# Down weights of the sparse layer: 128 rows instead of 96 in their load and in on-chip memory

## The chip, the cores and the metric

One core of a Trainium2 chip runs the whole program. The metric is device time in microseconds (us) of one launch; lower is better. All numbers are float32. The engines are named as in the profile: PE (TensorE), PEld (its weight loads), DVE (VectorE), ACT (ScalarE), POOL (GpSimd), SP (SyncE, which here only issues DMAs and waits).

## The reference, cut to what matters

Six sublayers follow each other on x of 4 x 256 x 256 (1024 tokens of width 256), each added to x and normalised. The third, `_L0_ffn_ref`, is the sparse layer that the change touches: 64 experts, 6 per token, 48 slots per expert, hidden width 96.

```python
E, K, H, F = (64, 6, 256, 96)
CAP = 2 * (T * K // E)                      # T = 256, so 48
buf = jnp.zeros((E, CAP + 1, H), x.dtype).at[se, slot].set(x[tok])[:, :CAP]
h = jax.nn.silu(jnp.einsum('ech,ehf->ecf', buf, w_gate)) * jnp.einsum('ech,ehf->ecf', buf, w_up)
out = jnp.einsum('ecf,efh->ech', h, w_down)
gathered = out[se, jnp.minimum(pos, CAP - 1)] * valid.astype(x.dtype)[:, None]
y = jax.ops.segment_sum(gathered * w, tok, num_segments=Tn)
...
x = _layernorm(x + _L0_ffn_ref(x, ...), axis=-1)
```

`w_down` has the shape (64, 96, 256): for each expert 96 rows, one for each hidden unit.

## The kernel before

The program runs its sublayers in order: window attention, cross attention, the sparse layer, a delta-rule attention, a latent attention and a second mixture. Weights of later stages are loaded while earlier stages compute. All loads that matter here are issued by SP, one after the other; a wait on SP holds up every load behind it.

**The weights of the sparse layer.** The 64 experts are cut into 16 groups of four (`M_GROUPS4 = 16`, `M_Q = 4`). For each group there are two loads: gate and up weights together (`load_gate_up`, L753, tile `mw_gu`, 128 partitions of 6144 bytes) and down weights (`load_down`, L757, tile `mw_d`, 96 partitions of 4096 bytes: four experts of 256 float32 each). Both tiles are rings of eight groups (`M_RING = 8`), so group g + 8 goes where group g was.

**When they are loaded.** `Experts.prefetch`, issued at the end of the window attention, loads groups 0 to 3 of both kinds, alternating (`M_EARLY = 4`), behind eight writes of zeroes to the DRAM buffer `placed` (L771). At the start of the cross attention SP stores `latent` and then issues the down weights of groups 4 to 7 in a row, followed by three loads of 1 MB for the absorbed attention weights (L503). The gate and up weights of groups 4 to 7 come in the sparse stage as their buffer comes free. Groups 8 to 15 are streamed while the experts compute (L843 to 847):

```python
for g in range(M_RING, NG):
    sp.wait_ge(hidden, g - M_RING + 1)
    ew.load_gate_up(sp, g)
    sp.wait_ge(tails_done, (g - M_RING) // 2 + 1)
    ew.load_down(sp, g)
```

**The expert loop.** Two groups make a block of eight experts; there are eight blocks. POOL gathers the tokens of a block by three indirect DMAs (L1286) up to three blocks ahead, and scatters its results by three more (L1296) into `placed`. PE goes through a software pipeline: `turn` transposes the gathered tokens of a block (L923, L926), `hidden_of` multiplies them by gate and up weights (L940, waits for `gu_loaded`), `turn_product` transposes the product (L951), `down` multiplies by the down weights (L963, waits for `d_loaded`) and `down_tails` does the same for the slots above 32 of an expert (L972). The matmuls of L963 and L972 take the down weights as the moving operand, over 96 rows. ACT and DVE stand between these steps. When all scatters have landed, SP loads `placed` back (L854) and the rows are summed.

On the host, `kernel` lays the down weights out as (16, 96, 1024) in DRAM (L3443). This is not in the metric.

Of the kernel before, what the change touches and what calls it, by code (L numbers as in the profile page):

```python
# [26 lines left out]
P = 128  # L27
BATCH, SEQ, DIM, CTX = 4, 256, 256, 64
# [9 lines left out]
M_E, M_K, M_F, M_GROUPS, M_KG, M_SCALE = 64, 6, 96, 8, 4, 2.5  # L38
# [60 lines left out]
class Env:  # L99

    def __init__(self, nc, ctx, at):
        self.nc, self.at = nc, at
        self.x = ctx.enter_context(nc.sbuf_tensor("x", [P, TILES, DIM], F32))
        self.xT = ctx.enter_context(nc.sbuf_tensor("xT", [P, KC, TOKENS], F32))
        self.const = ctx.enter_context(nc.sbuf_tensor("const", [P, sum(n for _, n in at.values())], F32))
# [20 lines left out]
def tools(nc, ctx, tag):  # L127

    own = []

    def clear():
        nc.clear_and_free_semaphores(own)
        nc.all_engine_barrier()  # L133

    ctx.callback(clear)

    def sb(name, shape, dt=F32):
        return ctx.enter_context(nc.sbuf_tensor(f"{tag}_{name}", shape, dt))

    def ps(name, shape, dt=F32):  # L140
        return ctx.enter_context(nc.psum_tensor(f"{tag}_{name}", shape, dt))

    def sem(name):
        own.append(nc.alloc_semaphore(f"{tag}_{name}"))
        return own[-1]
    return sb, ps, sem
# [572 lines left out]
M_Q, M_GROUPS4, M_RING = 4, 16, 8  # L719
M_HEAD, M_TAIL = 32, M_CAP - 32  # L720
# [10 lines left out]
class Experts:  # L731
# [3 lines left out]
    def __init__(self, nc, ctx, a, x_rows, placed):  # L735
        sb, _, sem = tools(nc, ctx, "mw")
        self.a, self.x_rows, self.placed = a, x_rows, placed
        self.w_gu = sb("gu", [P, M_RING, M_Q, 2, KC * M_F])
        self.w_d = sb("d", [M_F, M_RING, M_Q, DIM])
        self.rows = sb("rows", [P, M_TILES, DIM])  # L740
        self.wr, self.bias = sb("wr", [P, KC, M_E]), sb("bias", [P, M_E])
        self.wsg, self.wsu, self.wsd = sb("wsg", [P, KC, M_F]), sb("wsu", [P, KC, M_F]), sb("wsd", [M_F, DIM])
        self.router_loaded, self.shared_loaded, self.cleared, self.filled, self.kept = (
            sem(n) for n in ("router_loaded", "shared_loaded", "cleared", "filled", "kept"))
        held, late = self.rows[:].rearrange("p n c -> p (n c)"), self.w_gu[:, M_EARLY:M_RING, :, :, :].rearrange("p r q u f -> p (r q u f)")
        self.pair_w = [held[:, W_SIZE * n:W_SIZE * n + W_SIZE] for n in range(3)] + [late[:, W_SIZE * n:W_SIZE * n + W_SIZE] for n in range(3)]
        self.pairs_loaded = sem("pairs_loaded")
        self.k_cos, self.k_sin, self.kT = (late[:, TOKENS * n:TOKENS * n + TOKENS] for n in range(3))
        self.gu_loaded, self.d_loaded = ([sem(f"{n}{s}") for s in range(M_RING)] for n in ("gu_loaded", "d_loaded"))
# [27 lines left out]
def routed_experts(nc, env, ew, first, lf, latent_w, pairs):  # L777
# [7 lines left out]
    with ExitStack() as ctx:  # L785
        sb, ps, sem = tools(nc, ctx, "me")
# [18 lines left out]
        headT, tailT = sb("headT", [M_F, 2, 4, M_HEAD]), sb("tailT", [M_F, 2, 2, 2, 4 * M_TAIL])  # L805
        op, hp, tp, ht = ps("op", [P, 2, 512]), ps("hp", [P, 2, 512]), ps("tp", [P, 2, 512]), ps("ht", [P, 2, 512])
# [26 lines left out]
        with nc.Block() as block:  # L833
# [24 lines left out]
            def _(pe):  # L858
                pe.wait_ge(ew.router_loaded, 32)
                for t in range(TILES):  # L860
                    for k in range(KC):
                        mm = pe.matmul(op[:, 0, M_E * t:M_E * t + M_E], env.xT[:, k, P * t:P * t + P], ew.wr[:, k, :], start=(k == 0), stop=(k == KC - 1))
                mm.then_inc(routed, 1)
                pe.wait_ge(ew.shared_loaded, 48)
                for w, bank, s in ((ew.wsg, tp, gate_done), (ew.wsu, ht, up_done)):
                    for c in range(2):
                        for k in range(KC):
                            mm = pe.matmul(bank[0:M_F, c, :], w[:, k, :], env.xT[:, k, 512 * c:512 * c + 512], start=(k == 0), stop=(k == KC - 1))
# [31 lines left out]
                for t in range(TILES):  # L900
                    mm = pe.matmul(hp[M_E * (t // 4):M_E * (t // 4) + M_E, 0, P * (t % 4):P * (t % 4) + P], key[:, t, :], env.c("ident"), start=True, stop=True)
# [52 lines left out]
                def down(g):  # L954
                    s, h = g % M_RING, g % 2
                    pe.wait_ge(prod_copied, 2 * g + 2)
                    pe.wait_ge(ew.d_loaded[s], 16 * (g // M_RING) + 16)
                    if g == 0:
                        pe.wait_ge(put_ready, 1)
                    else:  # L960
                        pe.wait_ge(heads_kept, g)
                    for e in range(4):
                        mm = pe.matmul(op[M_HEAD * e:M_HEAD * e + M_HEAD, 0, DIM * h:DIM * h + DIM], headT[:, h, e, :], ew.w_d[:, s, e, :], start=True, stop=True)  # L963
                    mm.then_inc(heads_done, 1)

                def down_tails(b):
                    if b:
                        pe.wait_ge(tails_kept, b)
                    for e in range(2):
                        for at in range(4):  # L970
                            s, h = (2 * b + at // 2) % M_RING, at // 2
                            mm = pe.matmul(op[M_HEAD * at:M_HEAD * at + M_HEAD, 1, 0:DIM], tailT[:, b % 2, h, at % 2, M_HEAD * e:M_HEAD * e + M_HEAD],  # L972
                                           ew.w_d[:, s, 2 * (at % 2) + e, :], start=(e == 0), stop=(e == 1))
                    mm.then_inc(tails_done, 1)

                for i in range(NG + 3):
                    if i < NG and i % 2 == 0:
                        turn(i // 2)
                    if 1 <= i < NG + 1:
                        hidden_of(i - 1)  # L980
                    if 2 <= i < NG + 2:
                        turn_product(i - 2)
                    if i >= 3:
                        down(i - 3)
                        if i % 2 == 0:
                            down_tails((i - 4) // 2)
# [2433 lines left out]
def four_experts(w):  # L3420

    return w.reshape(M_GROUPS4, M_Q, w.shape[1], w.shape[2]).transpose(0, 2, 1, 3)
# [31 lines left out]
```

## Time and profile before

| | us |
|---|---|
| median of 3 runs | 1402.69 (1398.36 to 1403.57) |
| the profiled execution, time | 1398.35 |
| the profiled execution, span from the first to the last instruction | 1396.3 |
| of that, PE busy | 1269.1 (91%) |
| DVE busy / ACT busy / POOL busy | 814.1 / 547.2 / 523.1 |
| sum of down weight bytes loaded | 16 x 384 KB |
| all DMA traffic | 106.57 MB |

How to read it: the profile is of one execution. The span is cut by the sublayers, and every sublayer has its own limit, so the share of a busy engine over the whole says little about one of them. "DMA share" is the mean busy share of the 16 DMA engines in a stretch; it can go a little over 1 since packets overlap. "GB/s" is what they moved in it. Both together tell whether transfers are few (low share) or slow (high share, low GB/s).

### The profile page before, as it was taken

To read this page: it belongs to the slowest core of one execution; us is meant where nothing else is said; L and a number is where in the kernel's file an instruction comes from. 1 tells how busy PE (TensorE), PEld (TensorE's weight loads), DVE (VectorE), ACT (ScalarE), POOL (GpSimd) and SP (SyncE) were. 2 spreads that over 40 slices of the span, in tenths; PEclk is the share of its full clock that TensorE was granted. 3 is DMA by queue.
4 is the path that set the end of the run, shared out by engine and by line. 5 is a ranking of instruction groups with operands and counts; after the bars stand their busy time and mean duration, and the time that the engine had idled before them with its cause. 6 is when DMAs were issued, how large, how long until landed. Compare 5 with 4: busy or idle time off the path is not lost. (4 is left out here: it accounts for less than half of the span.)

```text
span 1396.3 us, 25099 instructions
## 1 busy us (share of the span) xinstructions
PE 1269.1 (91%) x9172; PEld 836.1 (60%) x9172; DVE 814.1 (58%) x1826; ACT 547.2 (39%) x1273; POOL 523.1 (37%) x597
## 2 busy tenths in 40 slices
PE   7999999947886787999999887899999989899998
PEld 4868778736445444677767676355555555344487
DVE  5464655556345565767766424487777774733253
ACT  4554637133123676667676331134443351000010
POOL 3453626532661467567567201322222201600010
PEclk9999999959998798999999867899999999999999
DMA  3010028533966202122121210100001206642100
GB/s 133 24 38 15 23 89 298 176 153 135 304 205 197 80 12 41 26 40 40 25 43 22 34 29 1 65 18 22 21 22 35 59 1 178 186 131 71 32 8 23
DMA packets 144167, 106.57 MB, mean 76 GB/s; under 512 B 87872, under 2 KB 130088, under 8 KB 142912
## 3 DMA queue, kind: packets, MB, share of 16 engines
q1 hardware_dynamic: 135904, 88.31, 22.0%
q0 software_dynamic: 4496, 13.33, 3.2%
q10 hardware_dynamic: 3664, 3.55, 0.8%
q8 instruction: 66, 1.08, 0.3%
q14 instruction: 37, 0.30, 0.1%
HBM read 84.16 MB, written 22.35 MB: 76 GB/s over the span
## 5 line engine op out<-in xcount | busy, mean ns | idle before, releaser
L2825 PE MATMUL la_banks<-la_xe,la_f_w 128*128 128x512 f32 x348 | 151.4, 593 | 3.8 <-DVE la_xe L3203 3.8
L2184 DVE SCALAR_TENSOR_TENSOR dh_front<-dh_pj,df_conv,dh_front 128x510 f32<-128x510 f32 x144 | 107.4, 746 | 75.7 <-ACT dh_front L1923 71.8
L3366 POOL TENSOR_TENSOR la_area<-la_area 128x512 f32<-128x512 f32 x48 | 60.3, 1277 | 174.0 <-DVE la_area L3046 153.6
L2825 PEld LDWEIGHTS la_banks<-la_xe,la_f_w 128*128 128x128 f32 x348 | 65.4, 190 | 83.9 <-issue 83.8
L346 POOL TENSOR_TENSOR wa_qkT<-lf_area 128x512 f32<-128x512 f32 x40 | 50.8, 1270 | 97.1 <-DVE lf_area L318 97.1
L3203 DVE TENSOR_TENSOR la_xe<-xT,la_area 128x1024 f32<-128x1024 f32 x29 | 52.8, 1837 | 55.3 <-PE la_banks L2825 48.2
L2943 ACT ACTIVATE la_area<-la_banks,la_nmax 128x256 f32<-128x256 f32 x128 | 58.9, 474 | 58.6 <-DVE la_nmax L3055 58.6
L350 POOL TENSOR_TENSOR mw_gu<-mw_gu,const 128x384 f32<-128x384 f32 x64 | 63.7, 1000 | 29.9 <-ACT mw_gu L381 29.9
L3386 POOL TENSOR_TENSOR la_o_rstd<-la_o_var,la_minus_half 128x1 f32<-128x1 f32 x8 | 6.4, 803 | 164.3 <-DVE la_o_var L3265 164.3
L2951 ACT COPY la_area<-la_banks 128x512 f32<-128x512 f32 x64 | 37.5, 589 | 56.3 <-PE la_banks L2674 56.0
L273 PE MATMUL wa_po<-wa_wo,mw_rows 128*128 128x256 f32 x256 | 56.6, 379 | 0.0
L2878 PE MATMUL la_banks<-la_y,la_area 128*128 128x256 f32 x256 | 56.2, 379 | 0.0
L3055 DVE TENSOR_REDUCE la_nmax<-la_banks 128x4 f32<-128x1024 f32 x32 | 39.1, 1222 | 26.9 <-PE la_banks L2660 26.7
L2878 PEld LDWEIGHTS la_banks<-la_y,la_area 128*128 128x128 f32 x256 | 48.4, 190 | 6.9 <-issue 0.5
L1637 PE MATMUL dh_pj<-xT,df_w 128*128 128x512 f32 x96 | 49.5, 642 | 3.1 <-PEq L133 3.1
L273 PEld LDWEIGHTS wa_po<-wa_wo,mw_rows 128*128 128x128 f32 x256 | 48.0, 190 | 6.2
L3066 DVE TENSOR_SCALAR la_area<-la_area,la_rec 128x256 f32<-128x256 f32 x128 | 50.3, 454 | 1.1
L1637 PE MATMUL dh_pj<-xT,dh_w 128*128 128x512 f32 x96 | 49.4, 641 | 0.0
L2627 PE MATMUL la_banks<-xT,lf_area 128*128 128x512 f32 x96 | 47.1, 634 | 2.5 <-PEq L133 2.5
L318 DVE TENSOR_TENSOR lf_area<-wa_swap,const 128x512 f32<-128x512 f32 x40 | 48.4, 1210 | 0.0
L2627 PE MATMUL la_banks<-xT,la_area 128*128 128x512 f32 x96 | 44.8, 602 | 0.0
L2674 PEld LDWEIGHTS la_banks<-const,la_area 128*128 128x128 f32 x256 | 28.6, 141 | 25.2 <-issue 22.6
(621 smaller groups left out, 3076.1 us busy)
## 6 DMA issues: line engine op xcount, KB each, us to landing
mw_gu<-in_L_ffn_gate_up SPq DMA_DIRECT2D x16, 768.0 KB
placed<-mw_rows SPq DMA_DIRECT2D x8, 768.0 KB, 10.0
mw_d<-in_L_ffn_down SPq DMA_DIRECT2D x16, 384.0 KB
mw_rows<-placed SPq DMA_DIRECT2D x8, 768.0 KB, 6.2
la_area<-w_table POOLq DMA_DIRECT2D x6, 1024.0 KB, 11.6
pairs<-me_picked SPq DMA_DIRECT2D x7, 704.0 KB
la_f_w<-in_L_ffn_q_proj SPq DMA_DIRECT2D x32, 128.0 KB, 2.3
la_f_w<-in_L_ffn_k_proj SPq DMA_DIRECT2D x32, 128.0 KB, 2.5
```

Of the source, the lines that this page charges most:

```text
L273: mm = pe.matmul(po[:, (t + 1) % 2, 0:DIM], encT[:, i, P * t:P * t + P], wos[:, i, :], start=(i == 0), stop=(i == A_G - 1))
L346: pool.tensor_tensor(qkT[:, m, 512 * c:512 * c + 512], t_cos[:, n % 2, :], t_sin[:, n % 2, :], ALU.add).then_inc(rotated, 1)
L350: pool.tensor_tensor(masked[:, u % 3, :], probs[:, u % 2, :], env.c("a_mask"), ALU.mult).then_inc(mask_done, 1)
L1637: mm = pe.matmul(pj[:, n % 2, :], w[a % 2][:, m, k, :], env.xT[:, k, 512 * s:512 * s + 512], start=(k == 0), stop=(k == KC - 1))
L2184: dve.scalar_tensor_tensor(dst, src[:, :, 0:SEQ - j], conv[:, a, m, D_CONV - 1 - j:D_CONV - j], dst, ALU.mult, ALU.add).then_inc(tapped, 1)
L2627: mm = pe.matmul(qb[:, n, :], wabs[i % 2][:, k, n, :], env.xT[:, k, 512 * c:512 * c + 512], start=(k == 0), stop=(k == KC - 1))
L2825: mm = pe.matmul(acc[c][m], f_w[n % SLOTS][:, m, k, :], xe[(n - U) % RING][:, k, :], start=first and k == 0, stop=last and k == KC - 1)
L2878: mm = pe.matmul(o_acc[t % 4], ae[t % RING][:, x, :], f_wo[:, x, :], start=(x == 0), stop=(x == F_E - 1))
L2943: ins = act.activation(e[:, u % 2, a, n, :], sc[bank(j, b)][:, a, n, :], ACT.Exp, bias=nmax[:, a, t:t + 1], accum_out=total[:, a, t:t + 1])
L3066: ins = dve.tensor_scalar(en[:, u % 2, a, n, :], e[:, u % 2, a, n, :], rec[:, a, 2 * b + n:2 * b + n + 1], None, ALU.mult)
L3203: dve.tensor_tensor(xe[(n - U) % RING][:], env.xT[:, :, HALF * c:HALF * c + HALF], wb[c][:, x:x + 1, :].to_broadcast([P, KC, HALF]), ALU.m ...
L3366: pool.tensor_tensor(qrot[:, c, n, :], prod[:, c, 2 * n, :], prod[:, c, 2 * n + 1, :], ALU.add).then_inc(rotated, 1)
```

## The change

The down weights get 128 rows in DRAM, rows 96 to 127 being zero, and the tile in on-chip memory gets 128 partitions; each of the 16 loads then moves 128 rows of 4096 bytes, 512 KB instead of 384 KB. The matmuls read the first 96 partitions of the tile, as before. Nothing else is touched: order of issue, waits and rings stay.

```diff
-        self.w_d = sb("d", [M_F, M_RING, M_Q, DIM])
+        self.w_d = sb("d", [P, M_RING, M_Q, DIM])
...
-                        mm = pe.matmul(op[M_HEAD * e:M_HEAD * e + M_HEAD, 0, DIM * h:DIM * h + DIM], headT[:, h, e, :], ew.w_d[:, s, e, :], start=True, stop=True)
+                        mm = pe.matmul(op[M_HEAD * e:M_HEAD * e + M_HEAD, 0, DIM * h:DIM * h + DIM], headT[:, h, e, :], ew.w_d[0:M_F, s, e, :], start=True, stop=True)
...
-                                           ew.w_d[:, s, 2 * (at % 2) + e, :], start=(e == 0), stop=(e == 1))
+                                           ew.w_d[0:M_F, s, 2 * (at % 2) + e, :], start=(e == 0), stop=(e == 1))
...
-        "L0_ffn_down": four_experts(given.pop("L0_ffn_w_down")).reshape(M_GROUPS4, M_F, -1),
+        "L0_ffn_down": np.pad(four_experts(given.pop("L0_ffn_w_down")).reshape(M_GROUPS4, M_F, -1), ((0, 0), (0, P - M_F), (0, 0))),
```

## Rows read from the trace of the kernel before

**Rows 1.** The page: the span, and part 1, busy time by engine.

```profile
span 1396.3 us, 25099 instructions
PE 1269.1 (91%) x9172; PEld 836.1 (60%) x9172; DVE 814.1 (58%) x1826; ACT 547.2 (39%) x1273; POOL 523.1 (37%) x597
```

**Rows 2.** The page, part 6: DMA issues of both weights, KB of each.

```profile
mw_gu<-in_L_ffn_gate_up SPq DMA_DIRECT2D x16, 768.0 KB
mw_d<-in_L_ffn_down SPq DMA_DIRECT2D x16, 384.0 KB
```

**Rows 3.** The tile mw_d: readers; ns min/median/max, first and last start.

```profile
L963 PE MATMUL me_op<-mw_d,me_headT x128: 377/379/404, 363.7 to 416.1; 96*32 96x256 f32 x128
```

**Rows 4.** The timeline of SP: start, us, issue.

```profile
213.24 1.14 SPq L753 DMA_DIRECT2D mw_gu<-in_L_ffn_gate_up  x1
214.42 1.14 SPq L757 DMA_DIRECT2D mw_d<-in_L_ffn_down  x1
...
261.04 2.24 SPq L757 DMA_DIRECT2D mw_d<-in_L_ffn_down  x4
...
275.36 1.28 SPq L503 DMA_DIRECT2D mw_gu<-in_L_xattn_pairs  x3
...
369.16 0.33 SPq L757 DMA_DIRECT2D mw_d<-in_L_ffn_down  x1
...
398.82 0.43 SPq L753 DMA_DIRECT2D mw_gu<-in_L_ffn_gate_up  x1
399.30 1.57 SPq L757 DMA_DIRECT2D mw_d<-in_L_ffn_down  x1
```

**Rows 5.** Windows over all engines; the last columns are PE clock, DMA share, GB/s.

```profile
350.00:420.00 70.00, 59.17 (x598) 33.06 (x594) 28.96 (x96) 15.60 (x48) 43.16 (x43) 0.95 0.80 251
```

**Rows 6.** Windows where the DMA queues are full, and the one after.

```profile
261.60:262.60 1.00, 0.99 (x3) 0.11 (x1) 0.27 (x2) 0.68 (x1) 1.00 (x2) 1.00 1.13 401
262.60:268.60 6.00, 5.24 (x30) 4.56 (x31) 4.12 (x10) 2.44 (x4) 1.31 (x2) 0.72 1.02 279
269.60:275.00 5.40, 5.40 (x31) 4.12 (x29) 3.85 (x14) 0.00 (x0) 0.53 (x1) 1.00 1.01 416
222.00:238.00 16.00, 16.00 (x126) 15.44 (x125) 6.54 (x22) 12.74 (x25) 10.37 (x12) 1.00 1.01 306
358.50:369.10 10.60, 9.28 (x102) 5.85 (x102) 5.14 (x19) 2.06 (x6) 5.30 (x6) 0.98 0.94 287
371.40:398.20 26.80, 23.59 (x226) 12.34 (x222) 11.06 (x36) 4.33 (x13) 18.23 (x18) 1.00 1.00 310
405.00:420.00 15.00, 12.44 (x152) 6.79 (x151) 6.30 (x23) 4.65 (x15) 8.84 (x9) 1.00 0.18 62
```

**Rows 7.** The timeline of PE in the expert loop: L923 opens a block.

```profile
364.92 0.74 PE L923 MATMUL me_tp<-const,mw_rows 128*128 128x128 f32 x4 [0.58 <-DMA mw_rows<-x_rows,me_take]
...
371.37 0.74 PE L923 MATMUL me_tp<-const,mw_rows 128*128 128x128 f32 x4
...
379.79 0.75 PE L923 MATMUL me_tp<-const,mw_rows 128*128 128x128 f32 x4
...
389.26 0.75 PE L923 MATMUL me_tp<-const,mw_rows 128*128 128x128 f32 x4
...
398.24 0.74 PE L923 MATMUL me_tp<-const,mw_rows 128*128 128x128 f32 x4
...
404.69 0.75 PE L923 MATMUL me_tp<-const,mw_rows 128*128 128x128 f32 x4
...
411.14 1.51 PE L940 MATMUL me_hp<-mw_gu,lf_area 128*48 128x192 f32 x16
...
415.89 0.64 PE L963 MATMUL me_op<-mw_d,me_headT 96*32 96x256 f32 x8 [0.58 <-DVE me_tailT L1195]
```

**Rows 8.** Who PE's L940 waited for, 350 to 422: total, times, longest.

```profile
PEld me_hp L940 <- issue: 9.2, 16, 1.2
```

## The prediction

> **What bounds the kernel now.** The page first: PE is busy 1269.1 of 1396.3 us [rows 1], so the program as a whole is PE's, and a change that leaves PE's instructions alone can only act where PE stands still. The down weights are 16 loads of 384 KB beside 16 of 768 KB [rows 2], and the list for their tile names the first reader at 363.7 us [rows 3]; everything before that is prefetch. So I read the windows of the sparse stage next: from 350 to 420 PE is busy 59.17 of 70 us with the DMA engines at a share of 0.80 [rows 5]. Then the timeline of PE inside it. A block of two groups, from one L923 to the next, takes 6.45 us from 364.92, then 8.42, 9.47 and 8.98 us, and 6.45 again from 398.24 [rows 7]. The three slow blocks hold 1.97 + 3.02 + 2.53 = 7.5 us over the pace of their neighbours. In that stretch, 371.4 to 398.2, the DMA share is 1.00; from 405 on it is 0.18 [rows 6]. What PE waits for there is not a weight load: no wait in the view names one, and the largest entry of the hidden matmuls is 9.2 us put down to "issue", in pieces of at most 1.2 us between matmuls of one group [rows 8]. I read this as PE short of its own instructions while the DMA engines are full, which is an inference: the view gives no releaser. It fixes where the change can act: through how long the queues stay full, not through the moment when a weight lands.
>
> **The change part by part.**
>
> The matmuls: their operands are the first 96 partitions either way, the same 96x256 form at 379 ns [rows 3]. Cost 0.
>
> Issue on SP: in the stretch where SP is held back, a 96-row and a 128-row load took 1.14 us each [rows 4]; the row count does not show in the issue. Cost 0.
>
> The transfers. Here I bound from both sides, since no down load of 128 rows is in the trace. Four down loads run almost alone from 262.6 to 268.6: share 1.02, yet only 279 GB/s [rows 6]. Just before, the 128-row store of `latent`, also 4096 bytes a row, ran at 401 GB/s, and just behind, 128-row loads ran at 416 with a share of 1.01 [rows 6]. The engines are busy in all three; with 96 rows they move a third less. A down load now costs 393,216 B / 279 GB/s = 1.41 us of full queues. With 128 rows it is 524,288 B, at 416 GB/s 1.26 us, at 401 GB/s 1.31 us: the larger load is cheaper by 0.10 to 0.15 us. That is the low bound of the gain. The high bound comes from the stretch where gate/up and down loads alternate, 222 to 238: share 1.01, 306 GB/s [rows 6], so a pair of 1,179,648 B takes 3.86 us; at 416 GB/s a pair of 1,310,720 B takes 3.15 us, 0.71 us less. There the slow down load seems to hold the other one up too. The bound on the loss is that the rate does not move with the rows: 131,072 more bytes a load at the 306 to 310 GB/s of the mixed stretches [rows 6], 0.42 to 0.43 us.
>
> Against the change speaks a rule of the Trainium skill, DMA: Bandwidth & Descriptors, section "Anatomy of one DMA": a transfer costs about 2.0 us plus its bytes over 436e3, whatever its rows (fitted there for the GpSimd path). By it a load gets 0.30 us dearer and eight of them 2.4 us, where the rows above give a gain. The windows disagree with a price by bytes alone: 279 against 416 GB/s at the same share.
>
> Where it counts: the eight early down loads are hidden. Groups 0 to 3 are issued from 214.42 and read from 363.7 on; groups 4 to 7 are issued at 261.04, and behind them SP has the 1 MB loads, of which the second three wait until 275.36 for PE's side [rows 3, 4], so some us more or less in front of them change nothing. Without that cover the loss bound is 4 x 0.43 = 1.7 us. Of the eight streamed loads none lands late: the last gate/up load is issued at 398.82 and used at 411.14, the last down load at 399.30 and used at 415.89 [rows 4, 7]; over 12 and over 16 us are room for less than 1 us of change each. Nobody waits longer for a weight.
>
> What is left is the time that the queues are full beside the expert loop. Eight pairs take 8 x 3.86 = 30.8 us of it now; with the change the low bound takes off 8 x 0.10 = 0.8 us (3%), the high bound 8 x 0.71 = 5.7 us (18%). I take the 18%, since the stage issues gate/up and down loads in turn as the stretch from 222 does; but it applies to the 7.5 us of PE's excess alone, which gives 0.18 x 7.5 = 1.4 us. By the low bound it is 0.2 us. I do not go higher, because the stretch 358.5 to 369.1, in which no down load is issued until its end, also has a share of 0.94 with only 287 GB/s [rows 4, 6]: the indirect gathers and stores slow the queues too. When the stage ends 1.4 us earlier, what follows it moves up as a whole; the clock is at 1.00 in the slow blocks [rows 6], so nothing is owed to it.
>
> **The sum.** 1398.35 - 1.4 = 1396.95 us against the profiled execution. That one is 4.3 us below the median of the three runs, so for the median: 1402.69 - 1.4 = 1401.3 us. A measurement of this kernel can tell about 0.5%, 7.0 us, from no change; the forecast is far inside.
>
> **The rivals.**
>
> Nothing moves: 1402.7 us. The full queues come from the gathers and from gate/up loads, or PE's excess has another source than the queues. For it speaks the 287 GB/s without down loads; against it that the blocks are back at 6.45 us as the queue empties. The Trainium skill has a rule that leads here, SBUF — State Buffer, section "Door 1: The DMA port swizzle": partitions n and n + 32 share a port, so 96 rows already give half of the ports as many rows as 128 would. By it the 128-row load takes as long as the 96-row one and gains nothing.
>
> The rate stays and the bytes count (the slower one): the 279 GB/s belong to reading this array, not to the 96 rows. Place: the full queues from 369.16 to about 405. Price: 8 x 131,072 B / 306 GB/s = 3.4 us more of them. PE then spends 3.4 us more in the slow regime, in which a block loses about 2.5 of 9 us: 0.9 us, 1403.6 us; if all 3.4 us reach the end, 1406.1 us. It decides as soon as the four lone loads run below 279 x 128/96 = 372 GB/s. The Trainium skill's price by bytes, cited above, points the same way. Against it: the 401 GB/s of the neighbour with the same row size.
>
> All of the excess goes: 1402.7 - 7.5 = 1395.2 us. If the uneven loads are what starves PE, the three slow blocks fall to 6.45 us. For it: the excess lies where down loads stream. Against it: queues that are still full for 25 us of the 30.8.
>
> The change does not do what it says: the load could still be cut into the same pieces and pad rows in extra ones. Then its share of engines shows it; the price is that of the slower case.
>
> **How the numbers follow.** Chances: a gain of 0.2 to about 3 us 0.55, nothing moves 0.20, the slower one 0.13, all of the excess 0.12. The likeliest gives 1401.3. The range reaches from the full excess, 1395.2, to the full price of the bytes, 1406.1; the three runs of before alone cover 5.2 us of it. Beyond 7.0 us lies only the upper end of the last case, helped by a low set of runs: faster 0.07. Nothing in the slower case reaches 7.0 us without a new wait, for which I leave 0.04. No change that can be told: 0.89.
>
> **What would show it.** The four lone down loads near 262 us should move 2.1 MB in about 5.2 us at 400 GB/s or more, where they now take 6; the alternating stretch from 222 should end about 2.8 us earlier; all traffic should grow by 16 x 131,072 B = 2.1 MB. In the expert loop the sum of the three slow blocks should fall from 26.9 us to about 25.4, the fast ones stay at 6.45, and no wait should name the weights. The forecast is wrong if the lone loads stay near 279 GB/s, if a slow block follows 398, or if PE's excess goes altogether. If the loads speed up and the blocks do not move, the fault is in the link from full queues to PE's "issue" time.

## The result, and the profile after

The changed kernel takes 1396.86 us, median of 16 runs (1394.0 to 1401.16), against 1402.03 us for the kernel before in as many runs of the same series. The ratio is 0.9968 with a 95% interval of 0.9955 to 0.9982: by it 4.5 us faster, between 2.5 and 6.3 (the two medians lie 5.2 us apart). That is under the 0.5% set for "no change" and three times the 1.4 us forecast.

The page of the changed kernel, its span, part 1 and two rows of part 6 (the last number there is the median from issue to landing), against [rows 1, 2]:

```profile
span 1394.9 us, 25099 instructions
...
PE 1266.9 (91%) x9172; PEld 835.3 (60%) x9172; DVE 812.9 (58%) x1826; ACT 548.4 (39%) x1273; POOL 526.0 (38%) x597
...
mw_gu<-in_L_ffn_gate_up SPq DMA_DIRECT2D x16, 768.0 KB, 12.5
mw_d<-in_L_ffn_down SPq DMA_DIRECT2D x16, 512.0 KB, 10.1
```

The counts of instructions are the same and the busy times nearly so. What is new is 16 x 128 KB of traffic (108.67 MB in all, 106.57 before, so the 2.1 MB forecast), and it is faster. The two executions shown here differ by only 1.4 us (1398.35 and 1396.95), far less than the medians do. One execution each was therefore not enough to find the place, and I took two more profiles of the kernel before (1399.36 and 1400.91 us, called the second and third below) and one more of the changed kernel (1399.96 us).

Two views carry the reading. The first is the DMA view of the stretch 372 to 400 us, in which the streamed loads run beside the expert loop: packets and rate, then one row for each kind of issue, with the median from issue to landing. The changed kernel:

```profile
DMA packets 2771, 10.73 MB, mean 383 GB/s; under 512 B 591, under 2 KB 593, under 8 KB 2766
...
mw_gu<-in_L_ffn_gate_up SPq DMA_DIRECT2D x6, 768.0 KB, 12.0
mw_d<-in_L_ffn_down SPq DMA_DIRECT2D x7, 512.0 KB, 10.1
...
mw_rows<-x_rows,me_take POOLq DMA_INDIRECT x9, 6.1
```

The kernel before, third profile, same stretch:

```profile
DMA packets 2098, 7.74 MB, mean 277 GB/s; under 512 B 541, under 2 KB 543, under 8 KB 2093
...
mw_gu<-in_L_ffn_gate_up SPq DMA_DIRECT2D x5, 768.0 KB, 21.1
mw_d<-in_L_ffn_down SPq DMA_DIRECT2D x6, 384.0 KB, 19.4
...
mw_rows<-x_rows,me_take POOLq DMA_INDIRECT x9, 8.6
```

The queues are full in both (share 1.01 and 1.02), yet 383 GB/s stand against 277. The third profile is the lowest of its kernel: the first moved 307 and the second 288 GB/s in this stretch; the changed kernel's second moved 381. What the change does not touch lands sooner too: a gate/up load in 12.0 us (both profiles of the changed kernel) instead of 19.8 and 21.1 (second and third of before), a gather in 6.1 and 6.8 instead of 8.7 and 8.6.

The second view is PE's timeline where L923 opens a block, as in [rows 7]. Changed kernel:

```profile
366.70 0.74 PE L923 MATMUL me_tp<-const,mw_rows 128*128 128x128 f32 x4 [0.21 <-DMA mw_rows<-x_rows,me_take]
...
373.71 0.75 PE L923 MATMUL me_tp<-const,mw_rows 128*128 128x128 f32 x4
...
380.16 0.74 PE L923 MATMUL me_tp<-const,mw_rows 128*128 128x128 f32 x4
...
386.61 0.74 PE L923 MATMUL me_tp<-const,mw_rows 128*128 128x128 f32 x4
...
393.95 0.74 PE L923 MATMUL me_tp<-const,mw_rows 128*128 128x128 f32 x4 [0.83 <-DMA mw_rows<-x_rows,me_take]
...
402.01 1.13 PE L923 MATMUL me_tp<-const,mw_rows 128*128 128x128 f32 x4 [1.55 <-DMA mw_rows<-x_rows,me_take]
```

Kernel before, third profile, the last three blocks and the gate/up matmuls of the last group; the last line is the same matmuls in the second profile:

```profile
383.08 0.74 PE L923 MATMUL me_tp<-const,mw_rows 128*128 128x128 f32 x4
...
392.28 0.94 PE L923 MATMUL me_tp<-const,mw_rows 128*128 128x128 f32 x4 [2.68 <-DMA mw_rows<-x_rows,me_take]
...
401.83 0.75 PE L923 MATMUL me_tp<-const,mw_rows 128*128 128x128 f32 x4 [1.45 <-DMA mw_rows<-x_rows,me_take]
...
411.66 1.51 PE L940 MATMUL me_hp<-mw_gu,lf_area 128*48 128x192 f32 x16 [1.74 <-issue]
...
411.81 1.51 PE L940 MATMUL me_hp<-mw_gu,lf_area 128*48 128x192 f32 x16 [1.13 <-issue]
```

In both kernels the last two steps from one L923 to the next are the slowest shown: 7.34 and 8.06 us after, 9.20 and 9.55 before. PE waits there for gathers by name. The second profile of before shows the same (9.30 and 9.12). The three slow blocks of [rows 7], stretched in the middle of a group by "issue", did not come back in any other profile. That first trace also lacks most of the landing records of these loads, so its page part 6 has no landing times [rows 2]. Whether its recording also disturbed the execution is open.

The last rows are the other half. They read "issue", that is, no releaser is shown, but the landing records of that trace give one: the last gate/up load, issued at 387.70 us, landed at 411.6, 23.9 us later, and L940 starts at 411.66. In the second profile it landed at 411.8, and L940 starts at 411.81. In the changed kernel the last one was issued at 391.2, landed at 403.3 and is read at 410.0.

These waits together, for gathers in the last two steps and for the last gate/up load, come to 4.9 and 5.9 us in the second and third profile of before (3.81 + 1.13, 4.13 + 1.74). In the changed kernel they come to 2.4 and 3.2 us, gathers alone, which is 2.6 us less on average.

The length of the loop, from its first L923 to the first load of `placed` (L854), holds all of this in one number, worked out from the timelines:

| | loop, us, each profile | mean |
|---|---|---|
| streamed loads of 96 rows (before x3, and two experiments below) | 68.9, 67.0, 69.2, 65.7, 70.6 | 68.3 |
| streamed loads of 128 rows (after x2, and one experiment below) | 65.1, 67.0, 65.5 | 65.9 |

The difference is 2.4 us, just short of the interval above (2.5 to 6.3), and the two rows overlap. The rest of the 4.5 us has no place that these profiles can show. Other stretches vary by 1 us and more within one kernel, the delta-rule stage most (442 to 448 us). One of them goes against the change: from the store of `latent` to SP's next store (L506) it takes 32.0 to 32.1 us at a mean granted clock of 0.76, or 33.3 us at 0.72. All six profiles of kernels that stream 128 rows, those of the experiments included, have the longer form, and only one of the seven others has it (the second of before). Why is not shown.

### The profile page after: what moved, and what is told of

It reads as the page before. It is cut to its first block and busy times, and to the rows that moved or that the text cites. A ratio compares the mean times of both kernels' runs of the same rounds, so it can differ in the third digit from the quotient of the medians.

```text
span 1394.9 us, 25099 instructions
## 1 busy us (share of the span) xinstructions
PE 1266.9 (91%) x9172; PEld 835.3 (60%) x9172; DVE 812.9 (58%) x1826; ACT 548.4 (39%) x1273; POOL 526.0 (38%) x597
## 2 busy tenths in 40 slices
DMA packets 144679, 108.67 MB, mean 78 GB/s; under 512 B 87872, under 2 KB 130088, under 8 KB 143424
## 5 line engine op out<-in xcount | busy, mean ns | idle before, releaser
L2674 PEld LDWEIGHTS la_banks<-const,la_area 128*128 128x128 f32 x256 | 28.6, 141 | 25.2 <-issue 22.7
```

The lines of the kernel that those rows point to most:

```text
L2674: mm = pe.transpose(tr[turn_bank(j, a)][:, P * (2 * l + n):P * (2 * l + n) + P], en[:, u % 2, a, n, P * l:P * l + P], env.c("ident"))
```

## The experiments

**What a load costs by itself.** SP issues nine sets of eight loads of 4096 bytes a row, each set once the one before has landed; the sets differ in rows and in the partitions they go to.

```diff
+for n in range(N):
+    sp.dma_start(t[0:128, n, :], w[n]).then_inc(landed[0], 16)
+sp.wait_ge(landed[0], 16 * N)
+for n in range(N):
+    sp.dma_start(t[0:96, n, :], w[n, 0:96]).then_inc(landed[1], 16)
+sp.wait_ge(landed[1], 16 * N)
...
+for n in range(N):
+    sp.dma_start(t[32:96, n, :], w[n, 0:64]).then_inc(landed[4], 16)
```

> A probe that computes nothing of the sublayers: SP alone issues nine sets of eight loads of 4096-byte rows, each set after the last has landed; it copies x to the output. Sets in order: 128 rows; 96 rows to partitions 0 to 95; 96 rows to 32 to 127; 64 rows to 0 to 63; to 32 to 95; to 64 to 127; 32 rows to 0 to 31; then 96 (from 0) and 128 again. 
The timeline of SP in this kernel; L18, L21, ... are the nine sets, and a set lasts from its start to the next one's:

```profile
5.75 3.75 SPq L18 DMA_DIRECT2D t<-in_w  x8
19.09 3.64 SPq L21 DMA_DIRECT2D t<-in_w  x8
33.12 3.78 SPq L24 DMA_DIRECT2D t<-in_w  x8
46.80 5.02 SPq L27 DMA_DIRECT2D t<-in_w  x8
59.06 5.00 SPq L30 DMA_DIRECT2D t<-in_w  x8
68.58 4.96 SPq L33 DMA_DIRECT2D t<-in_w  x8
80.57 3.56 SPq L36 DMA_DIRECT2D t<-in_w  x8
87.17 3.59 SPq L39 DMA_DIRECT2D t<-in_w  x8
101.55 3.78 SPq L42 DMA_DIRECT2D t<-in_w  x8
115.06 0.35 SPq L44 DMA_DIRECT2D out_x<-xs  x1
```

| rows, partitions | us for eight loads |
|---|---|
| 128, all | 13.34, and 13.51 again |
| 96, 0 to 95 | 14.03, and 14.38 again |
| 96, 32 to 127 | 13.68 |
| 64, 0 to 63 / 64 to 127 / 32 to 95 | 12.26 / 11.99 / 9.52 |
| 32, 0 to 31 | 6.60 |

Eight loads of 96 rows are no shorter than eight of 128; 64 rows in 32 to 95 are 2.5 to 2.7 us shorter than the same 64 in either half, though not as short as expected. It is one execution, in which the sets taken twice differ by 0.17 and 0.35 us. Neither a price by bytes nor one by rows can give these numbers; where the rows lie on the partitions counts. The Trainium skill has a rule of this kind, SBUF — State Buffer, section "Door 1: The DMA port swizzle": within 0 to 63, and within 64 to 127, partitions 32 apart share a port, so that 0 to 95 fill half of the ports and half-fill the others. The order of these sets agrees with it. The size agrees only in part: by the rule 32 to 95 would take as long as 0 to 31, and 0 to 63 as long as all 128, and they took 9.52 against 6.60 and 12.26 against 13.34 us.

**Which of the loads matters, and whether it is the source or the target.** Three kernels have 128 rows in only part: in the eight streamed loads, in the eight early ones, or in DRAM alone (all loads 96 rows).

```diff
 def load_down(self, sp, g):
     s = g % M_RING
+    n = P if g >= M_RING else M_F
-    sp.dma_start(self.w_d[:, s, :, :].rearrange("p q n -> p (q n)"), self.a["L0_ffn_down"][g]).then_inc(self.d_loaded[s], 16)
+    sp.dma_start(self.w_d[0:n, s, :, :].rearrange("p q n -> p (q n)"), self.a["L0_ffn_down"][g, 0:n]).then_inc(self.d_loaded[s], 16)
```

That is the first; the second has `n = M_F if g >= M_RING else P`, the third `n = M_F`.

> As the changed kernel, but only the streamed down loads, groups 8 to 15, move 128 rows; groups 0 to 7 move 96 into the same tile. Theory A (full queues beside the expert loop starve PE, and 128 rows empty them sooner): the whole gain, a ratio of about 0.997 to the kernel before (4 to 5 us). Rival E (the gain comes from the early loads, beside the attention stages): a ratio of 1.000.

> The counterpart: only groups 0 to 7 move 128 rows, the streamed groups 96. Theory A: 1.000 (within 0.1%), the three slow blocks of the expert loop are as before, some 27 us in all. Rival E: 0.997.

> The array in DRAM has 128 rows a group as in the changed kernel, but all 16 loads move its first 96 rows alone into partitions 0 to 95. Theory A: as before, 1.000. Rival F (the rate follows from where the groups lie in DRAM, 512 KB apart instead of 384): 0.997, and lone loads near 262 us at 400 GB/s.

Against the kernel before on the same chip (1399.37 us): streamed loads only 1396.13, ratio 0.9979 [0.9963, 0.9995]; early loads only 1399.3, 1.0000 [0.9985, 1.0015]; source only 1398.82, 0.9992 [0.9975, 1.0009]. Of the three only the streamed loads differ from no change, so the gain sits there; the early loads and the padded layout in DRAM give nothing that can be told, in intervals that would still allow a gain of 2.1 and 3.5 us. The three loops are among those of the table above: 65.5, 65.7 and 70.6 us. The 65.7 of the early-only kernel is the misfit: its last blocks are still slow (7.98 and 9.08 us), so one profile ranks kernels no better than that.

**How much the streamed down loads cost at all.** The kernel below leaves these eight out, so it computes with other weights; the second profile of the kernel before was taken with it, on the same chip.

```diff
-                    ew.load_down(sp, g)
+                    if g < 0:
+                        ew.load_down(sp, g)
...
-                    pe.wait_ge(ew.d_loaded[s], 16 * (g // M_RING) + 16)
+                    pe.wait_ge(ew.d_loaded[s], 16)
```

> Leaves out the eight streamed down loads, so groups 8 to 15 multiply by the down weights of groups 0 to 7; all else is as before. It gives the floor: all that these loads cost the expert loop in any form. Theory A2: the stretch from the first L923 to L854 falls to about 63 to 65 us, not lower, since POOL issues its 48 gathers and scatters one after the other at 1.3 us each; time 1394 to 1397 us. Theory G (the streamed down loads cost nothing, the difference is in the run): 69 us and 1399 us as before.

> The kernel before once more, for a second profile of the same program. The stretch from the first L923 to the first L854 took 68.9 us in the profile of before and 65.1 in that of the changed kernel; two kernels that stream 96 rows took 65.7 and 70.6 and had no slow block by issue. Theory A1 (the 8.4 to 9.5 us blocks by issue are what 96 rows cost): three slow blocks again, about 69 us. Theory A2 (the cost is in gathers that land late while the queues are full, and varies from one execution to the next): 65 to 71 us, blocks 6 and 7 waiting for gathers, issue waits that come and go.

Without these loads: 1391.86 us, 0.9945 [0.9925, 0.9966], loop 61.8 us, less than the 63 that I held to be the floor. In 372 to 400 the DMA share falls to 0.74, gathers land in 4.2 us and gate/up loads in 5.0 (medians). So the streamed down loads cost the kernel before about 7.7 us (0.55% of 1399.45; 4.8 to 10.5 by the interval), and making them a third larger gives back 2.5 to 6.3 of it.

**What holds the loop after the change.** There the last gate/up load has 6.7 us of room (403.3 to 410.0), and PE's longest named waits are for gathers. POOL issues them in the order three gathers, three scatters, back to back, each about 1.0 us and 0.3 us of gap, some 1.5 to 1.8 us. Six times 1.3 is 7.8 us a block where PE needs 6.45; in the changed kernel a round of six took 9.71 us (its gathers begin at 373.84, 383.55 and 393.26). If that is what is left, gathers issued earlier should remove it; only the depth changes:

```diff
-M_AHEAD = 3
+M_AHEAD = 6
```

I ran depths 4, 6 and 8 with 128 rows, and 6 with 96 rows.

> The changed kernel with M_AHEAD = 4 instead of 3: POOL issues the gathers of one block more before the first scatter. Theory A2 (after the change the expert loop is held by gathers that POOL issues late, behind scatters): the waits at blocks 6 and 7 (0.8 and 1.6 us) shrink, the stretch falls from 65.1 to 62 to 64 us, ratio to the kernel before 0.995 to 0.997. Theory H (the gathers wait for the full queues and not for POOL): the same 65 us, 0.997.

> The same with M_AHEAD = 6. Theory A2: no wait for a gather after the first three blocks, 60 to 63 us, ratio 0.994 to 0.996; beyond some number the scatters come late instead, which would show as a longer tail from the last L923 to L854 (19.0 us in the changed kernel). Theory H: as before, or worse, as more gathers stand in the full queues at once.

> The changed kernel with M_AHEAD = 8, so that all 24 gathers are issued before the first scatter. A2: the same as M_AHEAD = 6 to 0.1%, ratio 0.993 to 0.995, since PE waits for no gather after the second block there already. If the scatters come too late, a longer tail than 17.4 us and 0.996 or above.

> The kernel before, all down loads with 96 rows, but M_AHEAD = 6. So far: gathers of blocks 5 to 7 land 8.4 to 8.7 us after their issue where 96 rows are streamed and 6.1 to 6.7 us with 128 rows, and PE waits for them at blocks 6 and 7. Theory A2 (late gathers are the one channel by which the rows cost time): with the gathers issued early the rows no longer matter, blocks of 6.45 us, 61 to 63 us from the first L923 to L854, a ratio of 0.993 to 0.996 as with 128 rows (0.9937). Rival I (the full queues cost PE or the scatters something else as well): 64 us or more, 0.997 or above.

| rows, depth | us | ratio to before, 95% | loop, us |
|---|---|---|---|
| 128, 4 | 1395.36 | 0.9961 [0.9946, 0.9977] | 61.9 |
| 128, 6 | 1392.19 | 0.9937 [0.9921, 0.9953] | 61.3 |
| 128, 8 | 1394.8 | 0.9959 [0.9941, 0.9977] | 62.5 |
| 96, 6 | 1403.51 | 1.0023 [1.0008, 1.0038] | 69.0 |

With 128 rows and depth 6 the blocks run at 6.45 us from the third on. This is the version that beats both kernels: some 8.8 us under the one before. On the chip that depths 4 and 6 share, all six runs of depth 6 (1388.92 to 1393.02) lie below the median of depth 4, though the two intervals touch; depth 8, on another chip, is not told apart from 4 and missed the ratio I expected (0.993 to 0.995). With 96 rows the same edit costs time, and that fell against my expectation that gathers are the only way by which the loads act. The timeline of PE and the DMA view of 372 to 400, 96 rows at depth 6:

```profile
392.59 0.74 PE L923 MATMUL me_tp<-const,mw_rows 128*128 128x128 f32 x4
...
399.04 0.74 PE L923 MATMUL me_tp<-const,mw_rows 128*128 128x128 f32 x4
...
405.68 1.51 PE L940 MATMUL me_hp<-mw_gu,lf_area 128*48 128x192 f32 x16 [1.03 <-issue]
...
410.24 2.63 PE L940 MATMUL me_hp<-mw_gu,lf_area 128*48 128x192 f32 x16 [2.16 <-issue]
```

```profile
DMA packets 2306, 8.12 MB, mean 290 GB/s; under 512 B 667, under 2 KB 672, under 8 KB 2302
...
mw_gu<-in_L_ffn_gate_up SPq DMA_DIRECT2D x6, 768.0 KB, 16.8
mw_d<-in_L_ffn_down SPq DMA_DIRECT2D x6, 384.0 KB, 15.7
```

No block waits for a gather from 373 on, and the blocks are at 6.45 us to 399. Then the gate/up loads of the last three groups land at 401.3, 405.6 and 410.2, and L940 reads them at 401.4, 405.7 and 410.2. From the last L923 to L854 it takes 23.8 us, where 17.4 is what the three kernels of 128 rows show. With 128 rows at depth 6 the same three land at 398.5, 401.6 and 405.2, 1.6, 1.7 and 0.5 us ahead of their readers, and the queues empty sooner. Windows of 404 to 412, columns as in [rows 5], 96 rows and then 128:

```profile
404.00:412.00 8.00, 4.81 (x51) 3.12 (x45) 1.97 (x7) 1.30 (x4) 2.95 (x3) 0.90 0.68 202
```

```profile
404.00:412.00 8.00, 7.42 (x99) 3.80 (x95) 3.28 (x14) 2.54 (x8) 4.81 (x6) 1.00 0.17 63
```

So there are two limits one behind the other: gathers, and behind them the gate/up weights of the last groups. The 128 rows move both. With 96 rows the late weights explain why the loop is no shorter (69.0 us), not why the kernel is 0.23% slower: the profile is of its fastest run, 1397.53 us. Between the two kernels of depth 6 they are worth 0.86% (1.0023 - 0.9937, on two chips).

**The same kernels again**, the changed one and the one before, one more profile of each:

> The changed kernel once more, for a second profile. A2: 65 to 66 us from the first L923 to L854 (65.1 in the first), gathers of blocks 5 to 7 landing in 6 to 7 us (6.1), waits for them at blocks 6 and 7. If the difference of the two first profiles was chance: 67 to 70 us.

> The kernel before a third time. A2: 66 to 70 us from the first L923 to L854, gathers of blocks 5 to 7 landing in 8 to 9 us, and waits for them rather than blocks stretched by issue, which only the first profile of this program showed. Theory A1: three blocks of 8 to 9.5 us by issue as in the first profile.

Loops of 67.0 and 69.2 us; gathers of the last blocks land in 6.8 and 8.6 us, streamed gate/up loads in 12.0 and 21.1 (medians of 372 to 400). The 67.0 is what I had expected if the difference of the first two loops was chance, so by its length alone the loop does not decide. In the changed kernel's second profile the last two steps take 6.92 and 9.35 us, so one block can still be as slow as before. It is the landing times that separate the kernels cleanly: gathers of that stretch land in 8.4 to 8.7 us (median) in the four profiles that stream 96 rows at depth 3 and show landings, and in 6.1 to 6.8 in the three that stream 128.

## Why the prediction was right, and where it was wrong

The time lies in the range, which was wide (1395.2 to 1406.1), and the direction was right. The gain itself is 4.5 us and not 1.4, and 1396.86 us is nearer to the rival "all of the excess goes" (1395.2) than to the forecast (1401.3). The prediction had the cause half right: full queues that empty faster with 128 rows. The way from there to PE it had wrong, and that the sum still stayed below what can be told was in part luck. Of its signs, the traffic and the alternating stretch came as forecast; the lone loads did not speed up to 400 GB/s, and the three blocks of [rows 7] fell to 20.2 us together, not 25.4, with slow ones behind them.

**PE short of its own instructions.** Not borne out. The 9.2 us of [rows 8] are idle time of PEld, the weight loads, not of PE. PE's own line in the same view, 350 to 422, is

```profile
PE me_hp L940 <- issue: 2.8, 7, 0.8
```

No other profile shows the three stretched blocks. What PE waits for in the others is gathers and, in three of the other four with 96 rows at depth 3, the last gate/up load (0.3 to 1.7 us).

**Matmuls and issue, cost 0.** Held. In the experiment by itself eight loads of 128 rows took 3.75 and 3.78 us to issue, eight of 96 rows 3.64, 3.78 and 3.59.

**The pair of alternating loads, 3.86 to 3.15 us.** Held. Down loads of groups 0 to 3 land at 228.7, 231.8, 235.0 and 238.0 us in the changed kernel, 9.3 / 3 = 3.1 us a pair. In the kernel before (third profile) they land at 228.8, 233.4, 237.9 and 241.4, 4.2 us a pair, and in its second profile in 3.8 us a pair (231.5 to 243.0). The stretch ends 3.4 us earlier than in the third profile, 2.8 were forecast. Windows of it, after and then before (third profile; the first and second moved 319 and 332 GB/s there):

```profile
221.00:235.00 14.00, 13.11 (x103) 12.58 (x102) 5.06 (x18) 10.61 (x21) 9.77 (x10) 1.00 1.02 400
```

```profile
221.00:235.00 14.00, 14.00 (x109) 13.54 (x110) 5.34 (x18) 10.95 (x22) 9.44 (x10) 1.00 1.02 293
```

That a slow down load also holds up its neighbour, which the prediction took from one window, was the right choice of the two bounds: the gate/up loads of this stretch land 3.2 us apart after, 4.3 before (third profile).

**The lone loads, 2.1 MB in 5.2 us.** Wrong. From the first issue to the last landing they take 9.1 and 9.0 us in the two profiles of after, and 8.8, 9.1 and 9.0 in the three of before. A third more bytes go in the same time:

```profile
263.30:268.60 5.30, 4.53 (x22) 3.48 (x21) 3.42 (x9) 1.83 (x4) 1.30 (x2) 0.50 0.96 324
```

324 GB/s is below the 372 that I named as the point where the slower rival decides. That rival was still wrong, as the point was set for loads alone and the loop has them beside others. Among lone loads the rule of the Trainium skill that I cited for "nothing moves" (SBUF — State Buffer, "Door 1") has it right, equal time for 96 and 128 rows. In the alternating stretch it does not: there a pair takes 3.1 instead of 3.8 to 4.2 us. How the two kinds of loads get into each other's way inside the DMA engines no run here shows.

**The early loads are hidden.** Held within 0.15%: 1.0000 [0.9985, 1.0015] for 128 rows in those alone.

**"Nobody waits longer for a weight."** As a statement on the change it held, but the reasoning under it failed: that no streamed load lands late, so that a faster landing is worth nothing. It took the time from issue to use, 12 and 16 us, as room, and never asked for the time from issue to landing, which the first trace does not show. In the streamed stretch of the kernel before that is 9.6 to 25.2 us for gate/up loads (third profile). The last two land within 0.1 us of their reading, and the 1.7 us of "issue" ahead of L940 is this wait without its name; the second profile has 1.1 us of it. In the first profile there is no wait ahead of that L940 [rows 7], so for its own trace the statement may have been true.

**The size, 18% of 7.5 us.** This term is what made the forecast too small. The 7.5 us were the excess of three blocks of one execution, read as PE short of instructions. In five profiles of 96 rows the loop is 65.7 to 70.6 us, where the version that waits for neither gathers nor weights in its last six blocks (128 rows at depth 6) takes 61.3. The reachable sum was 7.0 us (68.3 - 61.3), by other waits than the one I named. That it comes close to the 7.5 is chance. Of it the 128 rows took 2.4 us in the profiles, a third and not 18%: gathers land some 2 us sooner and gate/up loads 8 to 9, where I had only the full stretch ending sooner.

**The rivals.** The price by bytes (slower) fell with the first experiment and the rate of 383 GB/s. That the load is cut into the same pieces with the pad rows in extra ones is what the packets show (144679 in all against 144167, 32 more a load); it is the price I gave it that fell. "Nothing moves" fell by the interval, which ends at 0.9982. "All of the excess goes" did not happen by this change alone: two blocks stay slow, held by gathers that POOL issues late; with those moved ahead it does happen, at 1392.19 us.

**What stays open.** The ratio gives 4.5 us and the loops 2.4; the lower end of the interval, 2.5, would almost close the gap. Why the first profile of before stretched three other blocks is not shown either. Nor is it tested in the loop whether the uneven filling is what slows the queues or the smaller number of rows: the same 384 KB spread over all 128 partitions, in shorter rows, was not run.

## What to carry to other kernels

Here loads to 96 partitions held up what was queued beside them. Where queues are full, try such a load padded to all 128 partitions and judge it by the landing times of its neighbours, not by its own bytes. Room for a load is use minus landing, not use minus issue; an "issue" wait in front of a matmul is to be compared with the landing of its weights. Issue gathers further ahead only once the queue drains fast enough for the weights: depth 6 with 128 rows came to 0.9937 of the time before, with 96 rows to 1.0023.

## What the runs showed of the hardware that was not expected

- Eight loads of 64 rows took 12.26 us on partitions 0 to 63 and 9.52 on 32 to 95, with the same source rows and the same 5.0 us of issue; 64 rows also took longer to issue than 96 or 128 (5.0 against 3.6 to 3.8 us).
- In full queues a 768 KB load can land 25.2 us after its issue; the same load took 5.0 us (median) once the streamed down loads were gone.
- At a DMA share of 0.99 to 1.02 the same stretch moved 277 to 307 GB/s with 96 rows (three profiles) and 381 to 383 with 128 (two): the share says that the engines are occupied, not that they move what they could.
- In three of the four kernels with gathers further ahead the third block grew to between 8.06 and 8.57 us, where it took 6.45 to 7.37 in the others; in the fastest, 128 rows at depth 6, it took 6.45.
